# First attention: V product, sums and transposes gathered in one visit a unit, sums by ones over all four key tiles

### What does this kernel compute?

```python
q = (latents @ q_w + q_b).reshape(b, k_len, NH, DH)
kv = (h @ kv_w + kv_b).reshape(b, p + k_len, NH, DH, 2)     # h = concat(x, latents): 512 keys
attn = jnp.einsum('bkhd,bnhd->bhkn', q, kmat) / DH
attn = jnp.where(full_mask[:, None, None, :], attn, -jnp.inf)
attn = jax.nn.softmax(attn.astype(jnp.float32), axis=-1)
attn_out = jnp.einsum('bhkn,bnhd->bkhd', attn, v).reshape(b, k_len, H)
attn_out = attn_out @ out_w + out_b + residual
```

### What does the change do?

The stage list is new, and unrolled over all 32 units. In step `u` TensorE first makes one visit with all 16 products AV of unit `u - 1`, the sums of unit `u - 2` (16 products with ones, over the four key tiles, no additions of `PT` before), and the transposes M of unit `u + 1`. Then come four parts of ST of `u`, S of `u + 2` and one projection product. ScalarE copies the output bank to `raw` (OC), from which VectorE takes reciprocal and scaled output (N); ScalarE also takes over the copies of V and of the maxima. S has one pair of banks of its own, read by one reduction over 1024 columns; the projections and the output have two banks. The weights are permuted on the way in (`by_dim`), so that the stack takes six DMAs with the mask row instead of twelve and one; GpSimd no longer copies parts of the stack or adds.

```diff
+        S_BANK = 3
+        X_BANKS = (5, 6)
-        GEN = (3, 4, 5, 6)
...
+        def step(u):
+            g, b = u % FT, u // FT
+            project = u + 3 < UNITS
+            out = [("AV", u - 1, 0)] * (u > 0) + [("SUM", u - 2, 0)] * (u > 1)
+            out += [("OC", u, 0)] * (u > 0) + [("M", u + 1, 0)] * (u + 1 < UNITS)
+            fill = {0: [("K", u + 3, 0), ("Q", u + 3, 0), ("V", b, 2), ("V", b, 3)],
+                    1: [("K", u + 3, 0), ("Q", u + 3, 0), ("OUT", b - 1, 0), ("OUT", b - 1, 1)],
+                    2: [("K", u + 3, 0), ("Q", u + 3, 0), ("V", b + 1, 0)],
+                    3: [("K", u + 3, 0), ("Q", u + 3, 0), ("V", b + 1, 1)]}[g]
             for j in range(HPG):
+                out += [("ST", u, j)] + [("S", u + 2, j)] * (u + 2 < UNITS)
+                for kind, v, x in fill[j:j + 1]:
+                    there = {"V": v < B, "OUT": v >= 0}.get(kind, project)
+                    out += [(kind, v, x)] * there
+                if j == 0 and u > 1:
+                    out += [("N", u - 2, 0)]
+                if j == 1 and u > 1:
+                    out += [("NS", u - 2, 0)]
+                if j == 1 and project:
+                    out += [("STACK", u + 3, 0)]
...
 TensorE
+                if kind == "S":
+                    if c.s > 0:
+                        pe.wait_ge(s_released, c.s)
+                    for q in range(QT):
+                        mm = pe.matmul(psum[:, S_BANK + q, :], QKS[0:97, slot, x, q * P:(q + 1) * P],
+                                       QKS[0:97, slot, x, LAT:QK], start=True, stop=True)
+                    mm.then_inc(s_filled, 1)
...
+                if kind == "SUM":
+                    for kt in range(KT):
+                        for j in range(HPG):
+                            mm = pe.matmul(psum[j * D:(j + 1) * D, OBANK, LAT:2 * LAT], ones[:, :],
+                                           PT[:, (HPG * v + j) % PT_HEADS, kt * LAT:(kt + 1) * LAT],
+                                           start=(alone and kt == 0), stop=(kt == KT - 1),
+                                           skip_group_check=True)
+                    mm.then_inc(sums_done, 1)
...
 ScalarE
+                    if kind == "OC":
+                        act.wait_ge(outs_done, min(v, UNITS))
+                        if v > 1:
+                            act.wait_ge(sums_done, v - 1)
...
+                        act.activation(raw[:, v % 2, cols], psum[:, OBANK, cols], ACT.Copy).then_inc(o_copied, 1)
...
 VectorE
+                    if kind == "S":
+                        dve.wait_ge(s_filled, c.s + 1)
+                        dve.tensor_reduce(mx[:, v % 2, :, x], psum[:, S_BANK:S_BANK + QT, :], AX_X,
+                                          ALU.max).then_inc(s_released, 1)
                     if kind == "N":
+                        sums = raw[:, v % 2, LAT:2 * LAT]
+                        outs = raw[:, (v + 1) % 2, 0:LAT]
+                        dve.wait_ge(o_copied, v + 2)
+                        dve.reciprocal(sums, sums).then_inc(recip_done, 1)
+                        dve.wait_ge(recip_done, v + 1)
+                        dve.tensor_tensor(outs, outs, sums, ALU.mult).then_inc(o_scaled, 1)
-                    if kind == "ADD":
-                        dve.wait_ge(outs_done, t * TURN + lv + 1)
-                        add_up(dve, t, lv, (0, 1), half_added, added)
...
 SyncE
+                        for r, q_src, k_src in ((1, src_hi, src_lo), (2, src_lo, src_hi)):
+                            rows = slice(r * D, (r + 1) * D)
+                            sp.dma_start(QKS[rows, slot, :, 0:LAT].bitcast(F32),
+                                         q_src[:, 0:LAT].bitcast(F32)).then_inc(stack_loaded[slot], 16)
+                            sp.dma_start(QKS[rows, slot, :, LAT:QK].bitcast(F32),
+                                         k_src[:, LAT:QK].bitcast(F32)).then_inc(stack_loaded[slot], 16)
+                        sp.dma_start(QKS[0:D, slot, :, :].bitcast(F32),
+                                     src_hi[:, :].bitcast(F32)).then_inc(stack_loaded[slot], 16)
+                        sp.dma_start(QKS[96:97, slot, :, LAT:QK].bitcast(F32),
+                                     mask_d[v // FT]).then_inc(stack_loaded[slot], 16)
```

More of the change, by code:

```diff
@@ L117, in attention0 @@
         w_hi = sem("w_hi")
-        w_lo = sem("w_lo")
+        w_lo = [sem(f"w_lo{m}") for m in range(4)]
         masked = sem("masked")
@@ L157, in attention0 @@
[L157 to L165, removed]
-            for j in range(HPG):
[L167 to L183, removed]
@@ L184, in step @@
             if g == 0:
[L185 to L188, removed]
+                out += [("XB", b - 1, x) for x in range(QT)] * (b > 0)
+            if g == 1 and b + 2 < B:
+                out += [("HL", b + 2, ft) for ft in range(STAGES)]
             if g == 2:
-                out += [("XL", b, 0), ("XL", b, 1)]
@@ L207, in attention0 @@
[L207 to L214, removed]
@@ L237, in add_up @@
[L237 to L246, removed]
+                out += [("XL", b, x) for x in range(QT)]
@@ new lines, in step, with counted @@
+            return out
+        TAIL = [("AV", UNITS - 1, 0), ("SUM", UNITS - 2, 0), ("OC", UNITS, 0), ("SUM", UNITS - 1, 0),
+                ("OC", UNITS + 1, 0), ("N", UNITS - 2, 0), ("NS", UNITS - 2, 0), ("N", UNITS - 1, 0),
+                ("NS", UNITS - 1, 0)]
+        TAIL += [("XB", B - 1, x) for x in range(QT)] + [("OUT", B - 1, x) for x in range(QT)]
+        def counted(stages):
+            out, ends, c = [], {}, Marks0(0, 0, 0)
+            for kind, v, x in stages:
+                end = {"M": ends.get(("S", v)), "AV": (ends.get(("ST", v)), ends.get(("V", v // FT))),
+                       "STACK": (ends.get(("ST", v - RING)), ends.get(("Q", v)), ends.get(("K", v)))}.get(kind)
+                out.append((kind, v, x, c, end))
+                c = Marks0(c.x + (kind in ("Q", "K", "V", "OUT")), c.s + (kind == "S"),
+                           c.piece + {"ST": HALVES, "M": 1}.get(kind, 0))
+                if kind == "ST":
+                    ends[kind, v] = c.piece
+                if kind == "S":
+                    ends[kind, v] = c.s
+                if kind in ("Q", "K", "V"):
+                    ends[kind, v] = c.x - 1
+            return out
@@ L376, in _, with claim_x, ring_bank @@
-            pe.sem_inc(av_done, 2)
-            walk(pe, stages)
+            def claim_x(c):
+                if c.x >= 2:
+                    wait_released(pe, c.x - 2)
+                return x_bank(c)
+            def ring_bank(piece):
+                if piece >= ST_BANKS:
+                    pe.wait_ge(ring_done, piece - ST_BANKS + 1)
+                return piece % ST_BANKS
+            for kind, v, x, c, end in WALK:
+                slot, g, b = v % RING, v % FT, v // FT
+                if kind in ("Q", "K"):
+                    m, cols = (Q, slice(KEYS - LAT, KEYS)) if kind == "Q" else (K, slice(0, KEYS))
+                    pe.wait_ge(ht_lo, FT * (b + 1))
+                    if v == 0:
+                        pe.wait_ge(w_lo[m], 1)
+                    bank, fs = claim_x(c), slice(g * P, (g + 1) * P)
+                    for ft in range(FT):
+                        mm = split_product(pe, psum[:, bank, 0:cols.stop - cols.start],
+                                           W_hi[:, m, ft, fs], W_lo[:, m, ft, fs],
+                                           hT_hi[:, ft, cols], hT_lo[:, ft, cols], ft == 0, ft == FT - 1)
+                    mm.then_inc(x_filled, 1)
+                if kind == "V":
+                    pe.wait_ge(ht_lo, FT * (v + 1))
+                    if v == 0 and x == 0:
+                        pe.wait_ge(w_lo[V_], 1)
+                    bank, ks = claim_x(c), slice(x * P, (x + 1) * P)
+                    for ft in range(FT):
+                        mm = split_product(pe, psum[:, bank, :], hT_hi[:, ft, ks], hT_lo[:, ft, ks],
+                                           W_hi[:, V_, ft, :], W_lo[:, V_, ft, :], ft == 0, ft == FT - 1)
+                    mm.then_inc(x_filled, 1)
+                if kind == "OUT":
+                    if x == 0:
+                        pe.wait_ge(o_lo, FT * (v + 1))
+                        if v == 0:
+                            pe.wait_ge(w_lo[O_], 1)
+                    bank, ls = claim_x(c), slice(x * P, (x + 1) * P)
+                    for ft in range(FT):
+                        mm = split_product(pe, psum[:, bank, :], OT_hi[:, ft, ls], OT_lo[:, ft, ls],
+                                           W_hi[:, O_, ft, :], W_lo[:, O_, ft, :], ft == 0, ft == FT - 1)
+                    mm.then_inc(x_filled, 1)
+                if kind == "S":
+                    if x == 0:
+                        if v < RING:
+                            pe.wait_ge(fixed_rows, v + 1)
+                        pe.wait_ge(stack_loaded[slot], (v // RING + 1) * STACK)
+                    if c.s > 0:
```

(150 more changed lines are left out.)

379 lines of the change are left out of this document (87 added, 292 removed).

### Where does the old version spend its time?

The page is one execution under the profiler, slowest core; times in us unless marked ns, Lnnn a source line. Parts: engine busy times, 40 slices in busy tenths (PEclk is TensorE's granted clock), DMA queues, the critical chain, the costliest instruction groups (busy, mean ns, idle before and its releaser), DMA issues. The chain is left out here.

```text
span 1554.3 us, 20676 instructions
## 1 busy us (share of the span) xinstructions
PE 1351.0 (87%) x7712; PEld 889.0 (57%) x7712; DVE 913.1 (59%) x1144; ACT 649.5 (42%) x1174; POOL 583.4 (38%) x576
## 2 busy tenths in 40 slices
PE   5898989989898974399999999956999998999983
PEld 3676766667676752287888888842444443444331
DVE  5487878787787866313232321146777766777750
ACT  3233334333333322244333322213776766677771
POOL 3143434333443424254100101043467646657533
PEclk9899999999999977599999999976999999999996
DMA  5433433343333320430202001027464565554421
GB/s 188 106 91 89 113 97 89 103 112 94 99 96 90 90 62 14 155 135 28 82 1 82 0 4 51 0 86 130 68 130 112 95 128 111 88 136 84 105 64 56
DMA packets 71475, 134.58 MB, mean 87 GB/s; under 512 B 17944, under 2 KB 23456, under 8 KB 71376
## 3 DMA queue, kind: packets, MB, share of 16 engines
q1 hardware_dynamic: 62864, 123.15, 32.4%
q0 software_dynamic: 8224, 9.52, 2.2%
q10 hardware_dynamic: 288, 0.59, 0.1%
HBM read 56.65 MB, written 13.21 MB: 45 GB/s over the span
## 5 line engine op out<-in xcount | busy, mean ns | idle before, releaser
L1298 DVE TENSOR_REDUCE a_mx<-ps 128x2 f32<-128x1024 f32 x256 | 308.7, 1222 | 108.8 <-PE ps L1196 108.8
L1260 ACT ACTIVATE a_PT<-ps 128x512 f32<-128x512 f32 x512 | 272.5, 595 | 106.5 <-PE ps L1216 106.2
L245 POOL TENSOR_TENSOR a_PT<-a_PT 128x256 f32<-128x256 f32 (+1 forms) x128 | 148.8, 1191 | 294.0 <-PE ps L353 294.0
L1216 PE MATMUL ps<-a_QKS 49*128 49x512 f32 x512 | 197.7, 462 | 21.1 <-DMA a_QKS<-a_mrow 12.4
L1196 PE MATMUL ps<-a_QKS 48*128 48x512 f32 x512 | 197.9, 480 | 16.4 <-DMA a_QKS<-a_srcM 12.1
L842 DVE TENSOR_TENSOR m_g_lo<-m_g,m_g_hi 128x512 fp32r<-128x512 f32 x64 | 46.8, 731 | 265.5 <-ACT m_g_hi L788 265.0
L1216 PEld LDWEIGHTS ps<-a_QKS 49*128 49x128 f32 x512 | 82.7, 189 | 181.2 <-ACT a_PT L1260 120.5
L449 DVE TENSOR_REDUCE a_mx<-ps 128x1 f32<-128x512 f32 x256 | 163.3, 679 | 31.6 <-PE ps L306 31.2
L405 ACT ACTIVATE a_PT<-ps 128x512 f32<-128x512 f32 x256 | 137.7, 593 | 75.9 <-PE ps L333 74.2
L1226 PE MATMUL ps<-a_PT,a_V 128*32 128x512 f32 x1024 | 138.9, 615 | 0.2 <-ACT a_PT L1260 0.2
L784 ACT ACTIVATE m_g<-ps,m_b_col 128x512 f32<-128x512 f32 x64 | 44.1, 689 | 222.8 <-PE ps L36 222.7
(11 more groups left out here) (139 smaller groups left out, 2614.0 us busy)
## 6 DMA issues: line engine op xcount, KB each, us to landing
a_QKS<-a_srcM SPq DMA_DIRECT2D x128, 128.0 KB, 5.1
a_QKS<-a_srcA SPq DMA_DIRECT2D x126, 96.0 KB, 2.1
a_QKS<-a_srcB SPq DMA_DIRECT2D x126, 96.0 KB, 2.2
a_QKS<-a_srcC SPq DMA_DIRECT2D x126, 96.0 KB, 2.2
a_stage<-hT SPq DMA_DIRECT2D x32, 256.0 KB, 3.0
m_stage<-w SPq DMA_DIRECT2D x16, 512.0 KB, 4.6
a_QKS<-a_srcA SPq DMA_DIRECT2D x64, 128.0 KB, 4.4
a_recips<-recips_rows POOLq DMA_DIRECT2D x32, 256.0 KB, 3.8
```

The lines of the kernel that those rows point to most:

```text
L245: eng.tensor_tensor(PT[:, head, 0:n], PT[:, head, 0:n], PT[:, head, n:2 * n], ALU.add).then_inc(step_sem, 1)
L1216: pe.matmul(psum[:, bank, :], QKS[rows, slot, pair, L + kt * P:L + (kt + 1) * P], QKS[rows, slot, pair, 0:L], start=True, stop=True).then_ ...
L1260: act.activation(PT[:, kt, 2 * a + pair, :], psum[:, c.piece % ST_BANKS, :], ACT.Exp, scale=SCALE).then_inc(ring_done, 1)
L1298: dve.tensor_reduce(mx[:, v % 2, q, pair:pair + 3:2], psum[:, bank:bank + 2, :], AX_X, ALU.max).then_inc(gen_released, 1)
```

### What were the times without the change?

| | |
|---|---|
| median of 3 runs | 1559.59 us (1556.98 to 1560.7) |
| profiled execution, own time | 1556.16 us |
| its span | 1554.3 us, mean granted TensorE clock 0.932 |
| busy, whole span | PE 87%, PEld 57%, DVE 59%, ACT 42%, POOL 38% |
| 200 to 400 us, inside the first attention | PE 182.50 us busy, DVE 157.97, ACT 68.87, POOL 76.83; clock 0.96 |
| 400 to 600 us | PE 173.78 us busy, DVE 149.52, ACT 68.10, POOL 71.78; clock 0.91 |
| last instruction of the first attention on DVE | 628.59 us |

### Did it help?

Run time went up by 6.7%.

The changed kernel takes 1663.45 us (median of 4, 1657.87 to 1670.5); the kernel before 1560.14 us beside it. The ratio is 1.067, 95% interval 1.062 to 1.071: slower, by 103 us.

What follows compares the result with a forecast made beforehand. The prediction took TensorE to set the pace in the first attention and summed -61 + 30 + 64 + 16 + 10 - 10 = +49 us to 1608 us, lowered to 1604 us, range 1565 to 1632, with chance 0.74 of slower.

Steps and rivals of the forecast that it cites:

- Old waits of TensorE gone, -61 us: First attention: waits for the row of maxima, output bank, maxima and additions all vanish, -1.9 us a unit, -61 us over 32.
- One visit of V products, sums by ones and transposes, 3.6 us long: TensorE: one visit lasts about 3.6 us where the old pieces took 2.7, +0.95 a unit, +30 us.
- A wait of 2.2 us at the third S in each unit, +64 us: S's third part waits for a reduction behind K's low part, reciprocal and scaling on VectorE: 2.2 us in 29 units, +64.
- AV waits 1.0 us for the exponentials in half the units, +16 us: Where the last part has no projection behind it, AV waits about 1.0 us for the last exponentials, +16 us.
- The rows of a new batch, +10 us: K of a new batch waits for its rows, the fourth of which is loaded late, +10 us.
- The last three units save 10 us: The last three units, now about 12.5 us each behind additions and sums, save about 10 us.
- TensorE sets the pace: In the first attention TensorE is the limit, 356 of 400 us busy, 23 units of 17.4 us; VectorE wasn't the limit.
- A little less is likelier, as idle gaps may absorb each other: The final forecast was put at 1604 us, below the summed 1608 us, because idle gaps may overlap.
- the reciprocal in time: VectorE reaching the reciprocal early enough that the reduction isn't waited for; without that term the sum is about 1544 us.

### Why was the prediction wrong: the wait was found, the loop through the stack was not?

The prediction forecast slower, 1604 us within 1565 to 1632, and 1663 us was measured: the direction was right, and the loss was 103 us where 44 were forecast.

The main cause of the loss is a pair of holds on TensorE that the rebuilding made. They account for some 80 of the 103 us. The first is the wait of S, the score product of the third head in each unit, for a reduction that stands behind the reciprocal in VectorE's list. Moving the reciprocal forward by one place took the kernel from 1663.5 to 1617.2 us. The second is the stack, the hi and lo parts of K and Q that DMA puts together for S. Its transfers now map 128 source partitions onto 32, and a 3 KB packet takes twice the time (400 ns for 200). With the reciprocal moved, twelve small transfers of the sizes and counts of before (some into wrong rows) took the kernel on to 1583.0 us.

The other 23 us were not tried one by one. Some of them are still the stack: leaving nearly all its bytes out gave 1548.7 us and moving all its bytes straight across, into the wrong rows, 1542.2 us, about 1% faster than the kernel before (ratio 0.989, 0.986 to 0.993). So the whole stack costs 69 to 75 us once the order is mended: 34 for the new form of the transfers, and 34 to 41 that the old form costs in this order of stages too. In the old order twelve small transfers gave 27 us.

Point by point:

- Old waits of TensorE gone, -61 us: right. Between 200 and 600 us neither the row of maxima, nor the output bank, nor the additions are waited for.
- One visit of V products, sums by ones and transposes, 3.6 us long: right, 3.59 us. Its price of +30 us was no fixed term of a sum. Taking 12 of the 16 products away gave 4 us in the changed kernel, since the wait for the stack took their place (3.40 us instead of 0.37 us ahead of the first S, with the step at 20.0 and 19.9 us), and 27 us where neither hold was there.
- A wait of 2.2 us at the third S in each unit, +64 us: the mechanism is right and measured at 1.98 us in 19 of 19 units, 57 us over 29, and it is shown by the move of the reciprocal. The sum left out what can follow it: in 11 of the 19 units the clock falls, and in the one shown (granted clock 0.58) the projection product behind takes 4.35 us instead of 2.76. Against the kernel before this is no added loss, as its own clock was 0.96 and 0.91 in the two halves of the 400 us, and 0.93 in both after. With useless products put into the wait, the V product ran at full speed each time, but the kernel took 1661.4 us, as the wait for the stack doubled from 10.3 to 21.3 us in 400.
- AV waits 1.0 us for the exponentials in half the units, +16 us: near. AV waits 7.2 us for exponentials and 3.9 us for copies of V in 19 units, together 0.58 us a unit, 19 us over 32.
- The rows of a new batch, +10 us: 3.3 us in 400, about half. The last three units save 10 us: not measured by itself. The last reciprocals follow each other 10.9, 10.6 and 3.3 us apart, where the last two gaps before were 13.5 and 12.5 us, but they stand at another place in the step.
- The step that failed is the ground of the sum, that TensorE sets the pace, with terms added up for TensorE and VectorE alone. The six transfers of the stack had no term, as if they cost what the twelve before did. In the changed kernel they keep all sixteen engines full for 8 us and close a loop of 19.9 us: S, K and Q, then 11.2 us from Q's low part to the next S. Where that loop is as long as TensorE's own work, a saving on TensorE turns into a longer wait.
- "A little less is likelier, as idle gaps may absorb each other" went the wrong way. Gaps did absorb what single changes freed on TensorE (the useless products and the shorter sums gained 2 and 4 us); they didn't lessen the loss.
- The start also had no term: the first ST comes at 66.7 us, before at 53.5. TensorE waits 7.9 us for the first stack there, and 1.3 to 1.8 us for the maxima of each S, because one pair of banks takes all S products with nothing between them. The form of the stack has a part in it: with the four straight transfers that first wait is 2.9 us and the first ST comes at 60.5. The rest was read from the traces and not tried by itself.
- The forecast named the way to a faster kernel as the reciprocal in time, with 1544 us. Moved forward, it gave 1617 us; only with the stack out of the way too was 1549 us reached.

What stays open is why the packets take twice as long. Four partitions into one is not enough by itself: with nearly all bytes left out the few such packets took 203 ns. A full queue is not enough either: as full, straight into 96 partitions, it has packets of 167 ns. Whether a full queue needs the four-into-one mapping for its 400 ns, or only a destination of 32 partitions, no run shows.

### What carries over to other kernels?

When a change merges transfers or folds partitions, price them from their packets under load, not by their number: here six transfers in place of thirteen, with the same bytes, kept the engines full for 8 us, with packets twice as long. Follow each value around the loop to where it is used one step later, and compare the length of that loop with the work of the busiest engine; the longer one sets the step, and an experiment that removes work and changes nothing shows which it is. In an in-order list, put a long operation that nobody waits for soon (a reciprocal) behind the last result that is already due, and ahead of one that is still being made.

### What did the runs show of the hardware that was not expected?

- After 1.97 to 1.98 us without work TensorE's granted clock fell within the next product in 11 of 19 units between 200 and 600 us, and stayed at 1.00 in the other 8, although the engine was busy for 84% of the stretch (4.4 to 4.6 us for twelve matmuls against 2.9 to 3.0). With eight useless products in the gap all V products ran at 390 to 391 ns a matmul.
- 3 KB packets from partition to partition inside the core took 167 ns (96 partitions straight, full queue), 200 ns (32 to 32, spaced), 203 ns (four into one, only a few of them) and 374 to 400 ns (128 onto 32, full queue) in the mean. Fewer and larger packets onto 32 partitions were worse, not better: three transfers 1651.4 us, five 1617.2 us.
- The reciprocal of 128x256 takes as long from SBUF (1.745 us) as from PSUM (1.737 us).
